# One step's drive loaded ahead of the coupling, shorter extra TensorE products in the fill, and the drain's products in another order

## The chip, the cores and the metric

The kernel runs on one core of one Trainium2 chip. The metric is the device time of one execution in microseconds (us). The times shown are the median of three runs with the lowest and the highest; one further execution was taken by the profiler.

## What is computed

A recurrence over 64 time steps (32 batch rows, 512 units, fourth-order Runge-Kutta) feeds a quantised feed-forward layer; its result is added to x, and an attention block and a last quantised layer follow.

```python
def _derivative(q, p, drive, coupling, bias):
    i_couple = jnp.tanh(q) @ coupling.T
    dq = q - q ** 3 / 3.0 - p + drive + i_couple + bias
    dp = EPSILON * (q + ALPHA - BETA * p)
# q, p: four stages of this per step, clipped to +-20; q of each step is kept
def bitlinear158(x, w):     # rows to 8 bits by their maximum, w to -1, 0, 1 by its mean magnitude
    ...
x = x + bitlinear158(gelu(bitlinear158(q_trace, w1)), w2)          # 512 -> 2048 -> 512
xn = rms_norm(x, g_norm) * (1 + scale) + shift                     # scale, shift = emb @ W_emb + b_emb
q, k, v = heads(xn @ W_qkv);  q, k = rms_norm per head             # 16 heads of 32
o = softmax(q k^T / sqrt(32)) v;  o = o + o @ W_out
x = x + fp8(o) @ fp8(weight) + bias                                # one scale for each tensor
```

## The kernel before

The recurrence is serial, and everything else is laid beside it. The 64 steps are 16 **groups** of 4 steps; a step has 4 stages, and one stage is one **slot**, so a group has 16 slots, 0 to 15, and the kernel's slots count on through the groups (slot 16 is slot 0 of group 1). Every engine has its own stream, written as `group(n, kind)` and walked slot by slot. In a slot, TensorE multiplies tanh(q) with the coupling (`couple`, 16 products 32x128, which the trace counts twice each: x32). In the slots of `LINEAR_ON_PE` it first adds the linear terms of the derivative (v in stage 0, lin later) by 4 products with the identity; in the others VectorE forms `rest` (`finish_rest`, L906) from the linear term and the cube. VectorE then adds the product to this (`new_state`, L936, two halves) and transposes it (L942), ScalarE takes the tanh (L704), and the next slot begins. GpSimd keeps p's terms in some slots (`beside_update`) and forms the small factors of the quantisation and of the head norms (`scales`, `head_factors`, L453 a power).

Beside the recurrence of group n runs the up part of group n-1 (`up_part`, gelu), the down part of group n-2 (`down_part`) and the projections to Q, K and V of n-2 and n-3 (`project`, 24 pieces of 4 products 32x256: 0 to 7 are Q, 8 to 15 K, 16 to 23 V, dealt to slots by `PRODUCTS`). Which parts a kind has is `parts(kind)`. Kinds 0, 1 and 2 are the **fill**, written out; kind 3 is the **loop** body, for groups 3 to 14; 15 is the last group with a recurrence; kinds 16, 17 and 18 are the **drain**: up, down and attention inputs in 16, down and attention inputs in 17, attention inputs alone in 18. After these come the attention over 16 pairs of batch rows, the output projection and the last product. The order within an engine is the order of the code: after `couple(s)` TensorE does that slot's `prepare`, down part, transposes, projections, head transposes and up part, as `group` lists them.

The fill also prepares the weights. ScalarE takes the magnitudes of w1 and w2 (L545, w1 in slots 6 to 9, w2 in 12 to 15) and later their signs (L551, slots 13 to 28), VectorE rounds (L784) and, in slots 28 to 31, turns the last layer's weight to fp8 (`wf_q`, L822). TensorE has an extra product in slots 0 to 14 and 28 to 34, `keep_warm` (L1157): the identity times the coupling, 128x512, whose result nobody reads. All TensorE products of this helper carry line L1150.

The loads: SP's queue carries the first state, the coupling (4 DMAs), the drive of group 1 (`load_drive(1)`, which holds until `drive_ready`, that is until GpSimd has added the bias to group 0's drive), w1 and the last weight wf, the gains, the condition, w2 and the rest, in this order. ScalarE's queue carries the bias and group 0's drive, 4 DMAs of 4 steps each. A `hold` is a wait with an empty instruction behind it.

## Time and profile before

| | us |
|---|---|
| median of 3 runs (lowest, highest) | 824.21 (823.78, 824.28) |
| the profiled execution | 824.85 |
| its span | 823.0 |
| TensorE busy | 781.2 (95% of the span) |
| VectorE busy | 675.6 (82%) |
| ScalarE busy | 494.1 (60%) |
| GpSimd busy | 264.2 (32%) |

The span runs from the first instruction to the last; 1.85 us of the execution lie around it. Busy shares are averages over stages of different kind: the fill ends near 175 us, the loop near 618, the drain near 672. Times in rows count from the start of the span. In a row of the timeline the bracket gives the idle time of that engine just before, and what ended it.

### The profile page before, as it was taken

The page shows a single profiled execution, that of the slowest core. Times are in us where ns is not written, and L with a number is a line of the kernel's source. Part 1 is how long each engine was busy: PE and PEld are TensorE (multiplying, and loading weights), DVE is VectorE, ACT ScalarE, POOL GpSimd, SP SyncE. Part 2 cuts the span into 40 slices and gives each one's busy share as a digit, 9 for nine tenths or more (in the row PEclk, how much of TensorE's full clock was granted, in tenths as well). Part 3 has the DMA queues.
Part 4 walks back from the last instruction along what each step waited for, and adds up shares of the span by engine and source line. Part 5 has one row for each costly group of instructions (what it writes and reads, how often), then busy time and mean ns, then how long its engine had stood idle before and what let it go on. Part 6 is the DMA issues. An engine that isn't in the chain of part 4 may idle for free.

```text
span 823.0 us, 47970 instructions
## 1 busy us (share of the span) xinstructions
PE 781.2 (95%) x18722; PEld 565.4 (69%) x18722; DVE 675.6 (82%) x2767; ACT 494.1 (60%) x1350; POOL 264.2 (32%) x435
## 2 busy tenths in 40 slices
PE   4978899999999999999999999999998999999986
PEld 2545566777777777777778777777774557888862
DVE  3789888999899998999999998999984227777757
ACT  1588665766676766766676766766667433332325
POOL 2002223443434253443444353443444431000000
PEclk9999999999999999999999999999999999999998
DMA  6954011111111011111111111111112214222105
GB/s 160 353 183 150 21 49 29 30 49 29 45 36 49 23 49 37 34 48 26 46 37 48 24 49 32 40 48 26 34 38 82 49 44 118 78 74 76 51 1 205
DMA packets 57745, 53.56 MB, mean 65 GB/s; under 512 B 10856, under 2 KB 44520, under 8 KB 57064
## 3 DMA queue, kind: packets, MB, share of 16 engines
q1 hardware_dynamic: 56868, 50.63, 20.8%
q8 instruction: 148, 2.42, 1.2%
q10 hardware_dynamic: 708, 0.33, 0.2%
q14 instruction: 21, 0.17, 0.1%
HBM read 34.15 MB, written 12.58 MB: 57 GB/s over the span
## 4 chain that ended last, share of the span: by engine, by line
PE 81%; DVE 6%; DMA 4%; ACT 2%; issue 2%; SPq 2%; POOL 1%; DVEq 0%; POOLq 0%; ACTq 0%
PE PS L1150 73%; DMA big<-in_w_T 3%; PE PS L1295 2%; PE PS L1349 2%; PE PS L1245 2%; PE PS L1266 1%; DMA W_c<-in_coupling_T 1%; PE PS L1374 1%; ACT wo L545 1%; POOL small L453 1%; DVE big L784 1%; DVE big L1135 1%; DMA x_tok<-in_x 1%; DVE W_x L1128 0%; DVE z L936 0%
## 5 line engine op out<-in xcount | busy, mean ns | idle before, releaser
L1150 PE MATMUL PS<-W_c,tanhT 128*32 128x128 f32 x8192 | 275.4, 275 | 22.3 <-DMA W_c<-in_coupling_T 11.5
L1150 PEld LDWEIGHTS PS<-W_c,tanhT 128*32 128x32 f32 x8192 | 223.3, 110 | 49.3 <-ACT tanhT L704 30.8
L1150 PE MATMUL PS<-W_x,arena 128*32 128x256 f32 (+1 forms) x3088 | 210.6, 381 | 1.4 <-ACT arena L627 1.4
L704 ACT ACTIVATE tanhT<-qT 128x64 f32<-128x64 f32 x510 | 102.2, 247 | 167.2 <-DVE qT L942 165.1
L1150 PEld LDWEIGHTS PS<-W_x,arena 128*32 128x32 f32 (+1 forms) x3088 | 98.0, 110 | 43.4 <-issue 2.2
L453 POOL TENSOR_TENSOR small<-small,minus_half 128x16 f32<-128x16 f32 x32 | 96.9, 3028 | 3.6 <-POOL small L449 2.0
L942 DVE STREAM_TRANSPOSE qT<-z 128x64 f32<-128x64 f32 x384 | 69.6, 218 | 0.0
L1150 PE MATMUL PS<-wo,r1T 128*32 128x512 bf16 x1024 | 67.2, 379 | 0.7 <-issue 0.4
L1150 PE MATMUL PS<-wo,arena 128*32 128x512 bf16 x1024 | 67.0, 379 | 0.0
L936 DVE SCALAR_TENSOR_TENSOR z<-PS,cubic 128x64 f32<-128x64 f32 x256 | 45.5, 219 | 23.6 <-PE PS L1150 20.7
L888 DVE SCALAR_TENSOR_TENSOR cubic<-sq,z 128x128 f32<-128x128 f32 x192 | 54.5, 284 | 12.0 <-ACT sq L538 11.9
L1150 PE MATMUL PS<-wo,W_c 128*128 128x256 f32 x256 | 62.3, 389 | 0.0
L538 ACT ACTIVATE sq<-z 128x128 f32<-128x128 f32 x192 | 56.4, 294 | 0.0
L608 ACT ACTIVATE arena<-arena,round_c,small 128x512 f32<-128x512 f32 x64 | 49.9, 805 | 4.4 <-POOL small L434 4.4
L1150 PEld LDWEIGHTS PS<-wo,W_c 128*128 128x128 f32 x256 | 46.3, 189 | 6.8
L476 POOL TENSOR_TENSOR p_b<-p_a,z 128x128 f32<-128x128 f32 x48 | 22.0, 458 | 90.3 <-DVE z L936 45.6
L595 ACT ACTIVATE arena<-PS,small 128x512 f32<-128x512 f32 x64 | 43.3, 678 | 7.4 <-PE PS L1150 6.7
L1150 PE MATMUL PS<-lin,ident 128*32 128x128 f32 x896 | 46.1, 274 | 0.8 <-DVE z L936 0.7
L481 POOL TENSOR_TENSOR p_c<-p_b,z 128x128 f32<-128x128 f32 x48 | 22.0, 459 | 75.3 <-PE PS L1150 38.3
L1150 PEld LDWEIGHTS PS<-wo,r1T 128*32 128x32 bf16 x1024 | 30.1, 97 | 22.2 <-issue 2.6
L1150 PEld LDWEIGHTS PS<-lin,ident 128*32 128x32 f32 x896 | 26.4, 109 | 27.1 <-issue 15.0
L954 DVE TENSOR_REDUCE small<-arena 128x1 f32<-128x512 f32 x64 | 43.3, 677 | 1.6 <-ACT arena L595 1.6
(151 smaller groups left out, 1373.1 us busy)
## 6 DMA issues: line engine op xcount, KB each, us to landing
big<-in_w_T SPq DMA_DIRECT2D x2, 4096.0 KB, 17.9
q_tok<-q_ring SPq DMA_DIRECT2D x256, 16.0 KB, 1.8
x_tok<-in_x SPq DMA_DIRECT2D x64, 64.0 KB, 2.0
x_dram<-x SPq DMA_DIRECT2D x64, 64.0 KB, 1.8
v_dram<-v_tok SPq DMA_DIRECT2D x64, 64.0 KB, 1.6
W_x<-v_dram SPq DMA_DIRECT2D x64, 64.0 KB, 2.2
big<-x_dram SPq DMA_DIRECT2D x16, 256.0 KB, 3.4
out_y<-big SPq DMA_DIRECT2D x16, 256.0 KB, 2.0
```

Source lines behind the costliest of these rows:

```text
L453: nc.gpsimd.tensor_tensor(rms_qk[:, hs], var_qk[:, hs], minus_half[:, :], ALU.pow).then_inc(S["qk_rms"], 1)
L476: nc.gpsimd.tensor_tensor(p_b[:, :], p_a[:, :], z[2][:, :], ALU.add).then_inc(S["p_b_ready"], 1)
L481: nc.gpsimd.tensor_tensor(p_c[:, :], p_b[:, :], z[3][:, :], ALU.add).then_inc(S["p_c_ready"], 1)
L538: nc.scalar.activation(sq[:, :], cur, ACT.Square, scale=SQUARE[stage]).then_inc(S["square_ready"], 1)
L595: nc.scalar.activation(h[:, N * c:N * c + N], ps_up[c % 2], ACT.Gelu, scale=k_q[5]).then_inc(S["gelu_done"], 1)
L608: nc.scalar.activation(hc, hc, ACT.Identity, scale=k_h[4], bias=round_c[:, :]).then_inc(S["h_rounded"], 1)
L704: nc.scalar.activation(tanhT[:, half(i)], qT[:, half(i)], ACT.Tanh, scale=(IN_SCALE[1:] + [1.0])[stage]).then_inc(S["tanh_ready"], 1)
L888: nc.vector.scalar_tensor_tensor(out=cubic[:, :], in0=sq[:, :], scalar=LIFT[stage], in1=cur, op0=ALU.subtract, op1=ALU.mult).then_inc(S["c ...
L936: nc.vector.scalar_tensor_tensor(out=new[:, half(i)], in0=ic[:, half(i)], scalar=OUT_SCALE[stage], in1=to[:, half(i)], op0=ALU.mult, op1=s ...
L942: nc.vector.transpose(qT[:, half(i)], new[:, half(i)]).then_inc(S["qT_ready"], 1)
L954: nc.vector.tensor_reduce(mx_h[:, c:c + 1], h[:, N * c:N * c + N], AX, ALU.max, apply_absolute_value=True).then_inc(S["h_absmax"], 1)
L1150: return nc.tensor.matmul(o, a, b, start=start, stop=stop)
```

## The change

1. **Loads.** ScalarE's queue brings only step 0's drive, in one DMA with its own semaphore. Steps 1 to 3 come on SP's queue right behind the coupling, and w1 and wf stand next, with group 1's drive behind them. GpSimd adds the bias to step 0 at once, and to steps 1 to 3 after slot 0.
2. **Linear terms.** In groups 0 and 1 every slot has its linear terms on TensorE: slots 0, 1, 9, 11, 14 and 15 get 4 products more, and VectorE's `rest` goes there, 12 in all.
3. **Extra products.** `keep_warm` is four products 32x256 in place of one of 128x512.
4. **Factors.** In `scales`, k[4] (the rounding factor) comes ahead of k[5]; rounding waits for one count less, gelu and the x1 addition wait for k[5] by a wait of their own. GpSimd's waits in `beside_update` stand in another order.
5. **Last weight.** The fp8 rounding moves from slots 28 to 31 to slots 0 to 3 of kind 17.
6. **Drain.** In kinds 16 and 17 the projections of slots 0 to 11 are dealt by `OLDER`, and kind 17's down part is one piece in slot 1. The squares of K's heads move from slot 4 to 8 in kind 17. K's head sums move from slot 5 to 10 in kind 17 and to 3 in kind 18, where Q's division is in slot 4.

```diff
--- before.py
+++ after.py
@@ -188,7 +188,7 @@
...
-        names = """ld_coupling ld_state ld_bias ld_w1 ld_w2 ld_emb ld_cond ld_bemb ld_gnorm ld_wqkv ld_gains
+        names = """ld_coupling ld_state ld_drive ld_bias ld_w1 ld_w2 ld_emb ld_cond ld_bemb ld_gnorm ld_wqkv ld_gains
             ld_wout ld_wf ld_bf drive_loaded x_loaded q_gathered x1_stored v_stored
@@ -255,13 +255,20 @@
...
+        LINEAR_ALL = 2
+
+        def linear_on_pe(kind, s):
+            return kind < LINEAR_ALL or s in LINEAR_ON_PE
+
...
             of_slots = [r for r in range(SLOTS) if r not in LINEAR_ON_PE]
-            return n * len(of_slots) + sum(r < s for r in of_slots)
+            if isinstance(n, int) and n < LINEAR_ALL:
+                return 0
+            return (n - LINEAR_ALL) * len(of_slots) + sum(r < s for r in of_slots)
@@ -305,10 +312,13 @@
...
-            load_drive(1)
+            for j in range(J):
+                sp.dma_start(drive_raw[B * j:B * j + B, 1:TS, :], x[:, 1:TS, NJ * j:NJ * j + NJ]
+                             ).then_inc(S["drive_loaded"], 16)
             sp.dma_start(w1_raw.rearrange("p (c n) -> p c n", c=KC),
...
             sp.dma_start(wf_raw[:, :, :], wf_T.rearrange("(c p) n -> p c n", p=P)).then_inc(S["ld_wf"], 16)
+            load_drive(1)
             for r in range(HR):
@@ -411,12 +421,16 @@
...
-            pool.wait_ge(S["drive_loaded"], 16 * J)
+            pool.wait_ge(S["ld_drive"], 16)
             nc.gpsimd.tensor_tensor(drive[:, 0, :], drive_raw[:, 0, :], bias_N[:, :], ALU.add
                                     ).then_inc(S["first_drive"], 1)
-            nc.gpsimd.tensor_tensor(drive[:, 1:TS, :], drive_raw[:, 1:TS, :],
-                                    bias_N[:, :].unsqueeze(1).broadcast_to([P, TS - 1, NJ]), ALU.add
-                                    ).then_inc(S["drive_ready"], 1)
+
+            def rest_of_first_drives():
+                pool.wait_ge(S["drive_loaded"], 16 * J)
+                pool.wait_ge(S["ic_ready"], 1)
+                nc.gpsimd.tensor_tensor(drive[:, 1:TS, :], drive_raw[:, 1:TS, :],
+                                        bias_N[:, :].unsqueeze(1).broadcast_to([P, TS - 1, NJ]), ALU.add
+                                        ).then_inc(S["drive_ready"], 1)
@@ -429,9 +443,9 @@
...
                 nc.gpsimd.tensor_tensor(k[3], k[2], minus_one[:, :], ALU.pow).then_inc(S[name], 1)
-                nc.gpsimd.tensor_scalar(k[5], k[2], 1.0 / 127, mean, ALU.mult, ALU.mult).then_inc(S[name], 1)
                 hold(pool, (name, base + 4))
                 nc.gpsimd.tensor_scalar(k[4], k[3], 127.0, k[1], ALU.mult, ALU.mult).then_inc(S[name], 1)
+                nc.gpsimd.tensor_scalar(k[5], k[2], 1.0 / 127, mean, ALU.mult, ALU.mult).then_inc(S[name], 1)
@@ -460,24 +474,28 @@
...
-                    if stage < 2 and s not in LINEAR_ON_PE:
-                        wait(pool, "rest_ready", rests_of(n, s + 1))
-                    else:
-                        wait(pool, ("lin3a_ready", "lin4a_ready", "lin4_ready", "v2_ready")[stage], step + 1 + stage // 3)
-                    wait(pool, "ic_ready", slot_of(n, s + 1))
                     if stage == 0:
...
                         wait(pool, "p_ready", step + 1)
-                        nc.gpsimd.tensor_tensor(p_a[:, :], p_st[:, :], q_ring[:, (t - 1) % TS, :], ALU.add
-                                                ).then_inc(S["p_a_ready"], 1)
                     elif stage == 1:
...
                         wait(pool, "state_ready", halves_of(n, s))
-                        nc.gpsimd.tensor_tensor(p_b[:, :], p_a[:, :], z[2][:, :], ALU.add).then_inc(S["p_b_ready"], 1)
                     elif stage == 2:
...
                         wait(pool, "p_rawed", step)
+                    wait(pool, "ic_ready", slot_of(n, s + 1))
+
+                    if stage < 2 and not linear_on_pe(kind, s):
+                        wait(pool, "rest_ready", rests_of(n, s + 1))
+                    else:
+                        wait(pool, ("lin3a_ready", "lin4a_ready", "lin4_ready", "v2_ready")[stage], step + 1 + stage // 3)
+                    if stage == 0:
+                        nc.gpsimd.tensor_tensor(p_a[:, :], p_st[:, :], q_ring[:, (t - 1) % TS, :], ALU.add
+                                                ).then_inc(S["p_a_ready"], 1)
+                    elif stage == 1:
+                        nc.gpsimd.tensor_tensor(p_b[:, :], p_a[:, :], z[2][:, :], ALU.add).then_inc(S["p_b_ready"], 1)
+                    elif stage == 2:
                         nc.gpsimd.tensor_tensor(p_c[:, :], p_b[:, :], z[3][:, :], ALU.add).then_inc(S["p_c_ready"], 1)
@@ -496,6 +514,8 @@
...
                         beside_update(s)
+                    if kind == 0 and s == 0:
+                        rest_of_first_drives()
@@ -526,9 +546,8 @@
...
                           ).then_inc(S["ld_bias"], 16)
-            for j in range(J):
-                act.dma_start(drive_raw[B * j:B * j + B, :, :], x[:, 0:TS, NJ * j:NJ * j + NJ]
-                              ).then_inc(S["drive_loaded"], 16)
+            act.dma_start(drive_raw[:, 0, :], x[:, 0, :].rearrange("b (j n) -> j b n", j=J)
+                          ).then_inc(S["ld_drive"], 16)
             for i in range(2):
@@ -576,7 +595,7 @@
...
                 def round_q():
-                    wait(act, "q_scale", at(n, 1, 6, 6))
+                    wait(act, "q_scale", at(n, 1, 6, 5))
                     wait(act, "r1T_ps", at(n, 1, 1, 0))
@@ -590,6 +609,7 @@
...
                     wait(act, "hT_ps", at(n, 1, 2, 0))
+                    wait(act, "q_scale", at(n, 1, 6, 6))
                     if kind == 1:
@@ -603,7 +623,7 @@
...
                 def round_h(level, c):
-                    wait(act, "h_scale", at(n, level, 6, 6))
+                    wait(act, "h_scale", at(n, level, 6, 5))
                     hc = h[:, N * c:N * c + N]
@@ -663,7 +683,7 @@
...
                         square_qk(0)
-                    if att and s == 4:
+                    if att and s == (8 if kind == G + 1 else 4):
                         square_qk(1)
@@ -816,12 +836,6 @@
...
                     round_weight(1, s - 12 - PIECES)
-                if 28 <= s < 28 + KC:
-                    if s == 28:
-                        dve.wait_ge(S["wf_step"], KC + 4)
-                    nc.vector.tensor_scalar(wf_q[:, s - 28, :], wf_raw[:, s - 28, :], wf_scale, None, ALU.mult,
-                                            saturate=False).then_inc(S["wf_step"], 1)
-
                 if s == 23:
@@ -837,6 +851,11 @@
...
                     nc.vector.tensor_scalar(gain_q[:, :], gain_q[:, :], float(D) ** -0.5, None, ALU.mult).then_inc(S["gains_ready"], 1)
+
+            def quantise_last_weight(c):
+                dve.wait_ge(S["wf_step"], KC + 4)
+                nc.vector.tensor_scalar(wf_q[:, c, :], wf_raw[:, c, :], wf_scale, None, ALU.mult, saturate=False
+                                        ).then_inc(S["wf_step"], 1)
@@ -898,7 +917,7 @@
...
                                                 ).then_inc(S["p_ready"], 1)
-                    if s in LINEAR_ON_PE:
+                    if linear_on_pe(kind, s):
                         return
@@ -924,7 +943,7 @@
...
                     t, stage = divmod(s, STAGES)
-                    if s in LINEAR_ON_PE:
+                    if linear_on_pe(kind, s):
                         wait(dve, "cubic_ready", slot_of(n, s + 1))
@@ -963,6 +982,7 @@
...
                     wait(dve, "down_ready", at(n, 2, 1, 1))
+                    wait(dve, "h_scale", at(n, 2, 6, 6))
                     wait(dve, "x_loaded", at(n, 2, 64, 64))
@@ -1009,6 +1029,9 @@
...
                         prepare(SLOTS * kind + s)
+                    if kind == G + 1 and s < KC:
+
+                        quantise_last_weight(s)
                     if up and s == 13:
@@ -1016,7 +1039,7 @@
...
                         head_norm(0)
-                    if att and s == 5:
+                    if att and s == {G + 1: 10, G + 2: 3}.get(kind, 5):
                         head_sums(1)
@@ -1154,7 +1177,8 @@
...
-                mm(PS[:, 7, :], ident[:, :], W_c[:, 0, :], True, True)
+                for cols in COLUMNS:
+                    mm(PS[cols, 7, 0:2 * P], ident[:, cols], W_c[:, 0, 0:2 * P], True, True)
@@ -1192,12 +1216,16 @@
...
+            OLDER = {G: {0: (10, 12), 1: (12, 15), 3: (15, 18), 4: (18, 21), 5: (21, 24)},
+                     G + 1: {0: (10, 12), 6: (12, 15), 7: (15, 18), 8: (18, 21), 9: (21, 24)}}
+            DOWN_LAST = {1: (0, FC)}
+
             def group(n, kind):
...
                     t, stage = divmod(s, STAGES)
-                    if s in LINEAR_ON_PE:
+                    if linear_on_pe(kind, s):
                         linear, name = ((v1, "v1_ready"), (lin2, "lin2_ready"), (lin3, "lin3_ready"), (lin4, "lin4_ready"))[stage]
@@ -1208,7 +1236,7 @@
...
                             m = mm(ic[B * j:B * j + B, :], tanhT[:, B * c:B * c + B], W_c[:, c, NJ * j:NJ * j + NJ],
-                                   c == 0 and s not in LINEAR_ON_PE, c == KC - 1)
+                                   c == 0 and not linear_on_pe(kind, s), c == KC - 1)
                     m.then_inc(S["ic_ready"], 1)
@@ -1251,9 +1279,9 @@
...
                         wait(pe, "hT0_ready", at(n, 2, 1, 1))
-                    if first == FC // 2:
-                        wait(pe, "hT1_ready", at(n, 2, 1, 1))
                     for c in range(first, end):
+                        if c == FC // 2:
+                            wait(pe, "hT1_ready", at(n, 2, 1, 1))
                         for cols in COLUMNS:
@@ -1300,12 +1328,14 @@
...
                         prepare(SLOTS * kind + s)
-                    if down and s in DOWN:
-                        down_part(*DOWN[s])
+                    downs = DOWN_LAST if kind == G + 1 else DOWN
+                    if down and s in downs:
+                        down_part(*downs[s])
                     if up and s == 5:
                         transpose_r1()
-                    if s in PRODUCTS and (down if s >= 12 else att):
-                        for k in range(*PRODUCTS[s]):
+                    products = OLDER.get(kind, PRODUCTS) if s < 12 else PRODUCTS
+                    if s in products and (down if s >= 12 else att):
+                        for k in range(*products[s]):
                             project(2 if s >= 12 else 3, k)
...
```

TensorE at its start, before (`L1150` is the product helper, the waits in brackets are semaphores):

```order
L1150 MATMUL PS<-W_c,tanhT 32x128 [waits tanh_ready,ld_coupling,consts_ready]
L1150 MATMUL PS<-W_c,tanhT 32x128 x7
L1150 MATMUL PS<-W_c,tanhT 32x128 [waits tanh_ready]
L1150 MATMUL PS<-W_c,tanhT 32x128 x7
L1150 MATMUL PS<-W_c,ident 128x512
```

And after the change, where the helper's line is L1173:

```order
L1173 MATMUL PS<-v,ident 32x128 [waits v1_ready,ld_coupling,consts_ready]
L1173 MATMUL PS<-v,ident 32x128 x3
L1173 MATMUL PS<-W_c,tanhT 32x128 [waits tanh_ready]
L1173 MATMUL PS<-W_c,tanhT 32x128 x7
L1173 MATMUL PS<-W_c,tanhT 32x128 [waits tanh_ready]
L1173 MATMUL PS<-W_c,tanhT 32x128 x7
L1173 MATMUL PS<-W_c,ident 32x256 x4
```

Four products of v stand ahead of the first coupling, and the first instruction waits for v; the extra product is four short ones.

SP's queue at its start, before (`arena` holds the drive, `big` the raw w1, `q_ring` the first state):

```order
L295 DMA q_ring<-in_cond 128x1x128
L297 DMA W_c<-in_coupling_T 32x4x512 x4
L305 DMA arena<-in_x 32x4x128 [waits drive_ready]
L305 DMA arena<-in_x 32x4x128 x3
L309 DMA big<-in_w1_T 128x4x2048
L311 DMA wf_raw<-in_wf_T 128x4x512
```

And after:

```order
L302 DMA q_ring<-in_cond 128x1x128
L304 DMA W_c<-in_coupling_T 32x4x512 x4
L316 DMA arena<-in_x 32x3x128 x4
L318 DMA big<-in_w1_T 128x4x2048
L320 DMA wf_raw<-in_wf_T 128x4x512
L312 DMA arena<-in_x 32x4x128 [waits drive_ready]
L312 DMA arena<-in_x 32x4x128 x3
```

Three steps of group 0's drive have come in behind the coupling, and w1 and wf now stand ahead of the load that waits for GpSimd.

VectorE at the end of kind 17 and in kind 18, before (`L992` is a head sum, `L999` a head division, `L1050` the first maximum of the attention):

```order
L979 SCALAR_TENSOR_TENSOR x<-x,small,arena 128x512 [waits x2_scaled,x1_rms]
L999 TENSOR_TENSOR qk_n<-PS,small 128x512 [waits qkT_ps,qk_rms]
L992 TENSOR_REDUCE small<-arena 128x16 [waits qk_var,qk_squared]
L999 TENSOR_TENSOR qk_n<-PS,small 128x512 [waits qkT_ps,qk_rms]
L992 TENSOR_REDUCE small<-arena 128x16 [waits qk_var,qk_squared]
L999 TENSOR_TENSOR qk_n<-PS,small 128x512 [waits qkT_ps,qk_rms]
L1050 TENSOR_REDUCE row_max<-PS 128x16 [waits logits_ready]
```

And after (`L1012` is the sum, `L1019` the division, `L1073` the maximum):

```order
L999 SCALAR_TENSOR_TENSOR x<-x,small,arena 128x512 [waits x2_scaled,x1_rms]
L1012 TENSOR_REDUCE small<-arena 128x16 [waits qk_var,qk_squared]
L1019 TENSOR_TENSOR qk_n<-PS,small 128x512 [waits qkT_ps,qk_rms]
L1012 TENSOR_REDUCE small<-arena 128x16 [waits qk_var,qk_squared] x2
L1019 TENSOR_TENSOR qk_n<-PS,small 128x512 [waits qkT_ps,qk_rms] x2
L1073 TENSOR_REDUCE row_max<-PS 128x16 [waits logits_ready]
```

K's last sum, which stood between the two last divisions, now stands ahead of both.

## Rows read from the trace of the kernel before

**Rows 1.** From the page: the span and the number of instructions.

```profile
span 823.0 us, 47970 instructions
```

**Rows 2.** Chain that ended last, first 70 us: start, duration, what was waited for.

```profile
15.01 0.43 SPq L309
...
22.12 21.86 DMA big<-in_w_T
```

**Rows 3.** DMA queues until 14 us: packets, MB, share of 16 engines (q1 SP's, q10 ScalarE's).

```profile
q1 hardware_dynamic: 708, 1.11, 38.4%
q10 hardware_dynamic: 708, 0.33, 12.8%
```

**Rows 4.** Timeline, fill: start, duration, engine, line, operation, out<-in, [idle before].

```profile
11.45 1.93 PE L1150 MATMUL PS<-W_c,tanhT 128*32 128x128 f32 x32 [11.45 <-DMA W_c<-in_coupling_T]
...
12.28 1.19 DVE L759 SCALAR_TENSOR_TENSOR v<-p_st,arena 128x128 f32<-128x128 f32 x2 [5.95 <-POOL arena L415]
...
14.20 0.28 DVE L906 SCALAR_TENSOR_TENSOR rest<-v,cubic 128x128 f32<-128x128 f32 x1
...
15.05 0.40 ACT L704 ACTIVATE tanhT<-qT 128x64 f32<-128x64 f32 x2 [8.32 <-DVE qT L942]
...
17.61 0.40 ACT L704 ACTIVATE tanhT<-qT 128x64 f32<-128x64 f32 x2 [1.96 <-DVE qT L942]
...
18.15 1.06 PE L1150 MATMUL PS<-W_c,tanhT 128*32 128x128 f32 x32
...
19.14 1.12 PE L1150 MATMUL PS<-W_c,ident 128*128 128x512 f32 x2
...
19.89 0.40 ACT L704 ACTIVATE tanhT<-qT 128x64 f32<-128x64 f32 x2 [1.67 <-DVE qT L942]
...
61.05 0.40 ACT L704 ACTIVATE tanhT<-qT 128x64 f32<-128x64 f32 x2 [1.11 <-DVE qT L942]
...
63.11 0.40 ACT L704 ACTIVATE tanhT<-qT 128x64 f32<-128x64 f32 x2 [0.42 <-DVE qT L942]
```

**Rows 5.** Timeline, magnitudes of w1 and w2 (both loads have the name in_w_T).

```profile
28.97 1.91 ACT L545 ACTIVATE wo<-big 128x2048 bf16<-128x2048 f32 x1 [1.62 <-DMA big<-in_w_T]
...
44.06 1.91 ACT L545 ACTIVATE wo<-big 128x2048 bf16<-128x2048 f32 x1 [1.07 <-DMA big<-in_w_T]
```

**Rows 6.** Windows: us, busy PE, PEld, DVE, ACT, POOL, PEclk, DMA share, GB/s.

```profile
18.00:20.00 2.00, 2.00 (x42) 1.24 (x42) 1.35 (x8) 0.33 (x3) 0.00 (x0) 1.00 1.01 426
88.00:90.00 2.00, 1.95 (x40) 1.79 (x40) 2.00 (x9) 1.64 (x4) 0.00 (x0) 0.52 0.03 8
200.00:600.00 400.00, 400.00 (x10840) 301.48 (x10832) 367.48 (x1706) 274.44 (x838) 168.04 (x271) 1.00 0.15 39
```

**Rows 7.** Timeline, end of group 1 and first slots of group 2.

```profile
88.43 1.98 PE L1150 MATMUL PS<-W_c,tanhT 128*32 128x128 f32 x32
...
94.72 0.50 DVE L822 TENSOR_SCALAR wf_q<-wf_raw,small 128x512 fp8e4<-128x512 bf16 x1
...
98.80 0.40 ACT L704 ACTIVATE tanhT<-qT 128x64 f32<-128x64 f32 x2 [0.32 <-DVE qT L942]
...
108.93 0.40 ACT L704 ACTIVATE tanhT<-qT 128x64 f32<-128x64 f32 x2 [0.92 <-DVE qT L942]
```

**Rows 8.** Timeline, drain.

```profile
633.10 0.69 ACT L595 ACTIVATE arena<-PS,small 128x512 f32<-128x512 f32 x1 [0.43 <-PE PS L1150]
...
644.55 2.10 ACT L614 ACTIVATE arena<-PS,unlift 128x1024 bf16<-128x1024 f16 x2
...
648.18 0.60 PE L1150 MATMUL PS<-W_x,arena 128*32 128x256 f32 x8
...
662.21 2.91 POOL L453 TENSOR_TENSOR small<-small,minus_half 128x16 f32<-128x16 f32 x1
...
665.76 0.68 DVE L992 TENSOR_REDUCE small<-arena 128x16 f32<-128x512 f32 x1
...
670.60 0.66 PE L1295 MATMUL PS<-ident,qk_n 128*128 128x128 f32 x4 [0.71 <-DVE qk_n L999]
```

## Prediction

> **What bounds the kernel now.** I read the page first, then the window table, the chain and the timeline. The profiled execution is 824.85 us, 823.0 of it span [rows 1]; it lies 0.64 above the median of the three runs, 824.21. From 200 to 600 us TensorE is busy 400.00 of 400.00 us at a granted clock of 1.00 [rows 6]. So in the loop of groups 3 to 14 only TensorE's own work counts, and the change leaves that alone: the same products stand in each of its slots. What can be won lies in the fill (groups 0 to 2) and in the drain. In the fill the measure is the distance from one tanh to the next, one per slot. The reader is to see in the timeline that slots 2 and 3 are 2.28 us apart (17.61 to 19.89), where slots 18 and 19 are 2.06 (61.05 to 63.11) [rows 4]: TensorE's extra product of 512 columns, 1.12 us, stands ahead of the coupling of the next slot. Two slots wait for a DMA instead: ScalarE 1.62 us for w1 at 28.97 and 1.07 us for w2 at 44.06 [rows 5], and the chain that ended last runs through that second landing [rows 2].
>
> **Start, slots 0 and 1.** Now the coupling lands at 11.45, its products take 1.93 us, but VectorE forms v only from 12.28, since GpSimd waits for four steps' drive; then `rest` at 14.20, and the next tanh at 15.05 [rows 4]. After the change one small DMA on ScalarE's queue brings one step, and the other three stand behind the coupling on SP's. So v exists when the coupling lands, and TensorE adds it: 4 products beside 16 (recorded x32), so a quarter of 1.93, 0.48. Until 14 us ScalarE's queue holds 12.8% of the DMA engines' time and SP's 38.4% [rows 3]; of the 0.33 MB on it 0.20 go, 60% of a quarter of the work or 15% of some 6 us: the coupling lands 0.9 earlier, at 10.55. The products end at 10.55 + 0.48 + 1.93 = 12.96, and from their end to tanh are about 0.4 with the first half ahead of the second: tanh near 13.3, 1.75 earlier. Slot 1 gives some back: a linear term (0.27 by a quarter of the later 1.06, up to 0.48) and a start nearer behind the extra product, about 0.5 in all. **1.2**. Bounds: 0.5 if the coupling lands where it did, 2.0 if slot 1 pays nothing.
>
> The Trainium skill says, in "DMA: Bandwidth & Descriptors" (section Queues, rings and completion order), that each DMA engine takes turns between the queue rows that have work, a packet at a time. By that rule the drive on ScalarE's queue delays a coupling that was issued beside it, and taking three quarters of it away brings the landing forward; the shares of the two queues above agree with both at work at once, and no row here tells by how much the one slows the other.
>
> **Shorter extra product.** One product of 128x512 becomes four of 32x256. The nearest row is four products of that shape in the projection (recorded x8), 0.60 us [rows 8]; the old one is 1.12 [rows 4]. So 0.52 off TensorE's queue where it is late. But a slot cannot go under 2.06 [rows 4], where VectorE and ScalarE follow on each other. Slots 2 to 5: 4 x (2.28 - 2.06) = 0.88, less a little for granularity: **0.84**. Slot 11, which also loses a `rest`: **0.2**. In the slots where ScalarE takes magnitudes or signs of a weight (6 to 9, 12 to 15), ScalarE sets the distance, and I cost it at nothing.
>
> **Weights.** w1 is issued at 15.01, behind the loads that wait for GpSimd's bias addition, and lands 13.96 later at 28.97 [rows 2, 5]. After the change it is issued behind the coupling and the three steps, before these have landed, and its data start near 11. At the 426 GB/s of the window table [rows 6] its 4.19 MB take 9.8 us: landed near 21. ScalarE wants it at 27.35 less 2.04 won so far, 25.3. Gain **1.62**, with 4 us to spare. w2 is issued at 22.12 and lands 21.86 later [rows 2]; ScalarE wanted it at 42.99, and will want it at 42.99 - 1.2 - 0.84 - 1.62 - 0.2 = 39.1. Its issue does not move (it stands behind the moved drive load, whose wait ends about a microsecond later, since GpSimd's addition now follows slot 0, and two issues fewer): some 22.3. Three prices for its transfer: 9.8 at full rate, 13.96 as w1, 21.86 as now: it lands at 32.1, 36.3 or 44.2. What lay ahead of it in the queue (w1 and wf) is now gone before it is issued, where it was half to come, so I take w1's price or some 2 us more: in time, and the wait is gone: **1.07**. Sum of the start: 1.2 + 0.84 + 0.2 + 1.62 + 1.07 = **4.9**.
>
> **Groups 1 and 2.** Slots 17, 25 and 27 lose `rest` (0.28 [rows 4]) in front of the addition that ends the slot, for 0.43 us of TensorE that is idle there: 3 x 0.2 = **0.6**. Slots 28 to 31, 88.43 to 98.80: a coupling of 1.98 us at a granted clock of 0.52, the long extra product in each, and the fp8 rounding of the last weight (0.50 at 94.72) on VectorE [rows 6, 7]. The rounding moves to group 17, where VectorE has the head sums and divisions of one pair and the x1 row and waits for TensorE and GpSimd between them: nothing, and 0.5 if one lands ahead of a division. These four would give 4 x 0.52 = 2.1 at most from the product; VectorE's own work keeps part: **1.2** (0.55 for slot 28, where the product too runs slowly, 0.4 and 0.25 behind it). Slots 32 to 35, 98.80 to 108.93, are 10.13 us or 2.53 a slot [rows 7], against 8.24 for four at 2.06: at most 1.9, of which the transposes of the hidden rows (TensorE work that stays) keep some: **1.55**. Together **3.35**. The low clock at 88.43 is kept.
>
> **Loop.** The order of the two factors (k[4] first), the later wait of gelu and of the x1 addition, and GpSimd's waits in another order move ends on ScalarE and GpSimd by fractions of a microsecond, all beside a TensorE that is never idle [rows 6]: nothing. Behind the added waits stand ScalarE's gelu and VectorE's later terms; the factor they wait for is one GpSimd instruction after the one waited for before. If that cover is gone somewhere, 12 groups x at most 0.2 = 2.4 either way.
>
> **Drain.** Group 16: the up products are no longer split by projections; ScalarE's wait of 0.43 at 633.10 [rows 8] goes: **0.5**, with the small ones around it. Group 17: the down products begin right behind the second transposes, but `hT0` leaves ScalarE only half way through the 2.10 us at 644.55 [rows 8]; the projections that filled this now come later: TensorE idle 0.3 to 0.45, **-0.4**. Group 18: K's head sums, at 665.76, stand behind Q's division, and this waits for a GpSimd power from 662.21 to 665.12 [rows 8]. K's own power would follow at some 666.9. With the sums ahead, K's power need only wait for GpSimd to finish Q's, and can start 0.9 or more earlier, near 666.0. K's transposes at 670.60 waited 0.71 for their division [rows 8]; such an advance removes that: **0.7**. Net **0.8** (0.2 if the power starts no earlier, 1.3 if group 17 loses nothing).
>
> **Sum.** 4.9 + 3.35 + 0.8 = 9.05: 815.8 for a profiled execution, **815.2** at the median (0.64 lower).
>
> **Rivals.** (A) w2 still lands near 44.2, because its time from issue to landing, and not the queue ahead of it, is what 21.86 measures. For it: issue does not move, and 21.86 is twice what its size needs at 426 GB/s. Against: w1's 13.96. Then tanh 12 stands where it stood, the 4.9 are lost, and 4.15 remain: 820.05. (B) The fill falls to its floor everywhere: slots 32 to 35 give 1.9, slots 28 to 31 2.1, the start 2.0 instead of 1.2: 2.1 more than I sum, 813.1. (C) The change hardly acts, since something that no row shows (the first packets, the loop's head) keeps the old times: within 1.6 of before. (D) Slower: less work in the extra products lets TensorE's clock fall. The mechanism shows at 88.43: behind stretches in which TensorE waited for ScalarE, the clock was granted at 0.52, the lower of its levels (1.2 against 2.4 GHz), and a coupling took 1.98 us against 1.06 [rows 4, 6, 7]. If it stays there in the slots that have the shorter product, each PE-bound one pays 0.92: 14 of them (2 to 5, 10 to 12, 28 to 34) 12.9, and the ScalarE-bound 6 to 9 some 2.4, 15.3 in all; less 9.05 that is 6.2 slower, 830.4. It decides from ten slots on. Against: with 0.43 + 1.06 + 0.60 of work in a slot of 2.06 TensorE has no idle time to speak of, and between 18 and 20 us, with the old product, it is busy 2.00 of 2.00 at 1.00 [rows 6].
>
> The Trainium skill, in "TensorE: Matmul & The Clock Gate" (section What's actually happening), says that the clock is granted by how busy the array has been, and falls after idle stretches. By that rule D needs idle time in the slots, not short products as such; the row at 88.43, behind slots with one coupling each, agrees.
>
> **Chances.** Forecast (813.8 to 817.5) 0.62; A 0.18; B 0.10; C 0.05; D 0.05. The range reaches from B's side, with the bounds of the drain, to A: 812.5 to 820.3. About 0.2% (1.65 us) is what a measurement of this kernel can tell from no change. Faster by more 0.90, within 0.05, slower 0.05.
>
> **What would show it.** Right: first coupling products behind four of v, second tanh near 13.3; the magnitudes of w1 and w2 without a DMA ahead of them; tanh 12 some 4.9 earlier; distances of 2.06 to 2.1 in slots 2 to 5 and near 2.2 in 32 to 35; the loop's group period unchanged; an idle piece of 0.3 to 0.45 ahead of group 17's down products; no wait ahead of group 18's second transposes of K. Wrong: ScalarE idle ahead of w2's magnitudes (A), a granted clock of 0.5 in the first 110 us outside 88 to 90 (D), or new gaps of TensorE in the loop.

## The result and the profile after

Eleven runs of either kernel: 819.61 us after (816.28 to 822.66), 826.01 before (823.78 to 827.97), ratio 0.9923, 95% interval 0.9902 to 0.9944. On the 824.21 that the forecast started from this is 6.4 us less (4.6 to 8.1), 817.9; the forecast was 9.0 less. With 817.9 the range of the forecast (812.5 to 820.3) holds, but not the narrower one (813.8 to 817.5) that it gave a chance of 0.62. The profiled executions are 824.85 and 817.11 us, spans 823.0 and 815.2: 7.8 apart. The profile shows more than the medians, since the profiled run of after was one of its quickest; why runs differ so much stands below.

The tanh rows divide the 7.8. Tanh k is the one that begins slot k, so tanh 1 is the second one; slot k lasts from tanh k to tanh k+1:

| stretch (start of tanh) | before | after | won | forecast |
|---|---|---|---|---|
| to tanh 2 | 17.61 | 19.11 | -1.50 | 1.2 |
| slots 2 to 5 | 9.13 | 8.32 | 0.81 | 0.84 |
| slot 6 (w1) | 4.14 | 2.41 | 1.73 | 1.62 |
| slots 7 to 11 | 11.51 | 11.57 | -0.06 | 0.2 |
| slot 12 (w2) | 3.59 | 2.90 | 0.69 | 1.07 |
| slots 13 to 27 | 42.12 | 41.71 | 0.41 | 0.6 |
| slots 28 to 31 | 10.70 | 9.44 | 1.26 | 1.2 |
| slots 32 to 35 | 10.13 | 8.60 | 1.53 | 1.55 |
| tanh 36 to the last | 507.66 | 505.70 | 1.96 | 0 |
| last tanh to the end | 206.41 | 205.44 | 0.97 | 0.8 |

The DMA queues of after until 14 us, the view of [rows 3]:

```profile
q1 hardware_dynamic: 1273, 2.27, 79.3%
q10 hardware_dynamic: 264, 0.13, 4.4%
```

SP's queue holds twice the share that it had: w1 is already on it. The timeline of after's first 30 us, the view of [rows 4]:

```profile
9.01 0.49 DVE L779 SCALAR_TENSOR_TENSOR v<-p_st,arena 128x128 f32<-128x128 f32 x2 [3.19 <-POOL arena L425]
...
13.14 0.66 PE L1173 MATMUL PS<-v,ident 128*32 128x128 f32 x8 [13.14 <-DMA W_c<-in_coupling_T]
...
13.54 1.96 PE L1173 MATMUL PS<-W_c,tanhT 128*32 128x128 f32 x32
...
16.17 0.40 ACT L724 ACTIVATE tanhT<-qT 128x64 f32<-128x64 f32 x2 [9.95 <-DVE qT L961]
...
16.53 1.91 PE L1173 MATMUL PS<-W_c,tanhT 128*32 128x128 f32 x32
...
19.11 0.40 ACT L724 ACTIVATE tanhT<-qT 128x64 f32<-128x64 f32 x2 [2.34 <-DVE qT L961]
...
20.32 0.61 PE L1173 MATMUL PS<-W_c,ident 128*32 128x256 f32 x8
...
21.18 0.40 ACT L724 ACTIVATE tanhT<-qT 128x64 f32<-128x64 f32 x2 [1.47 <-DVE qT L961]
...
27.94 1.89 ACT L564 ACTIVATE wo<-big 128x2048 bf16<-128x2048 f32 x1
```

v is formed from 9.01 to 9.50, where it was formed from 12.28 to 13.47, but the coupling lands at 13.14 instead of 11.45, and everything waits for it. Slot 2 then takes 2.07 (19.11 to 21.18); the extra product at 20.32 takes 0.61. The magnitudes of w1 at 27.94 wait for nothing ([rows 5] had 1.62), and nor do those of w2, but TensorE has an idle piece of 0.57 beside them that is put down to issue:

```profile
42.15 1.90 ACT L564 ACTIVATE wo<-big 128x2048 bf16<-128x2048 f32 x1
...
42.93 0.73 PE L1173 MATMUL PS<-W_c,tanhT 128*32 128x128 f32 x17 [0.57 <-issue]
```

The end of the fill and the drain, the views of [rows 7] and [rows 8]:

```profile
95.46 0.40 ACT L724 ACTIVATE tanhT<-qT 128x64 f32<-128x64 f32 x2
...
104.06 0.40 ACT L724 ACTIVATE tanhT<-qT 128x64 f32<-128x64 f32 x2 [0.17 <-DVE qT L961]
```

```profile
630.47 2.37 PE L1173 MATMUL PS<-W_x,arena 128*32 128x256 f32 x40 [2.38 <-ACT arena L647]
...
638.59 3.64 PE L1173 MATMUL PS<-wo,arena 128*32 128x512 bf16 x64 [0.46 <-ACT arena L634]
...
655.50 2.91 POOL L467 TENSOR_TENSOR small<-small,minus_half 128x16 f32<-128x16 f32 x1
...
657.79 0.69 DVE L1012 TENSOR_REDUCE small<-arena 128x16 f32<-128x512 f32 x1 [2.77 <-ACT arena L653]
658.44 0.69 DVE L1019 TENSOR_TENSOR qk_n<-PS,small 128x512 f32<-128x512 f32 x1
...
658.96 2.90 POOL L467 TENSOR_TENSOR small<-small,minus_half 128x16 f32<-128x16 f32 x1
...
663.02 0.60 PE L1323 MATMUL PS<-ident,qk_n 128*128 128x128 f32 x4
```

From 95.46 to 104.06 four slots take 8.60. In the drain TensorE waits 2.38 for the x2 rows in group 16 and 0.46 for `hT0` ahead of the down products of group 17. K's sum (657.79) now stands ahead of Q's division (658.44), K's power starts 0.55 behind the end of Q's, and K's transposes no longer wait for GpSimd.

### The profile page after: what moved, and what is told of

It reads as the page before. It is cut to its first block and busy times, and to the rows that moved or that the text cites. A ratio compares the mean times of both kernels' runs of the same rounds, so it can differ in the third digit from the quotient of the medians.

```text
span 815.2 us, 48430 instructions
## 1 busy us (share of the span) xinstructions
PE 771.6 (95%) x18950; PEld 568.4 (70%) x18950; DVE 669.9 (82%) x2755; ACT 493.7 (61%) x1350; POOL 260.5 (32%) x435
## 3 DMA queue, kind: packets, MB, share of 16 engines
HBM read 34.15 MB, written 12.58 MB: 57 GB/s over the span
## 5 line engine op out<-in xcount | busy, mean ns | idle before, releaser
L1173 PE MATMUL PS<-W_c,tanhT 128*32 128x128 f32 x8192 | 276.2, 275 | 6.3 <-ACT tanhT L724 5.4
L1173 PEld LDWEIGHTS PS<-W_c,tanhT 128*32 128x32 f32 x8192 | 223.5, 111 | 28.7 <-ACT tanhT L724 20.7
L1173 PE MATMUL PS<-W_x,arena 128*32 128x256 f32 (+1 forms) x3088 | 209.1, 381 | 3.2 <-ACT arena L647 3.2
L1173 PEld LDWEIGHTS PS<-W_x,arena 128*32 128x32 f32 (+1 forms) x3088 | 98.4, 110 | 45.2 <-ACT arena L647 3.7
L955 DVE SCALAR_TENSOR_TENSOR z<-PS,cubic 128x64 f32<-128x64 f32 x272 | 48.9, 220 | 31.8 <-PE PS L1173 26.1
L1173 PE MATMUL PS<-wo,r1T 128*32 128x512 bf16 x1024 | 67.0, 379 | 0.5 <-DVE x L988 0.3
L1173 PE MATMUL PS<-wo,arena 128*32 128x512 bf16 x1024 | 66.5, 379 | 0.5 <-ACT arena L634 0.5
L1173 PE MATMUL PS<-wo,W_c 128*128 128x256 f32 x256 | 62.3, 389 | 0.0
L1173 PE MATMUL PS<-lin,ident 128*32 128x128 f32 x976 | 51.1, 277 | 4.6 <-DVE z L955 4.5
L1173 PEld LDWEIGHTS PS<-wo,W_c 128*128 128x128 f32 x256 | 46.3, 190 | 6.8
L1173 PEld LDWEIGHTS PS<-lin,ident 128*32 128x32 f32 x976 | 28.7, 110 | 31.9 <-issue 18.1
L439 POOL TENSOR_SCALAR small<-small 128x1 f32<-128x1 f32 x32 | 9.0, 281 | 114.9 <-DVE small L981 86.4
L1173 PEld LDWEIGHTS PS<-wo,r1T 128*32 128x32 bf16 x1024 | 29.9, 97 | 22.2 <-issue 1.6
L732 ACT ACTIVATE W_x<-W_x 128x1024 f32<-128x1024 f32 x16 | 16.9, 1057 | 45.8 <-DVE W_x L1077 45.8
```

The costliest lines, as they stand in the source:

```text
L732: nc.scalar.activation(expo[m], expo[m], ACT.Exp).then_inc(S["exp_ready"], 1)
L955: nc.vector.scalar_tensor_tensor(out=new[:, half(i)], in0=ic[:, half(i)], scalar=OUT_SCALE[stage], in1=to[:, half(i)], op0=ALU.mult, op1=s ...
L1173: return nc.tensor.matmul(o, a, b, start=start, stop=stop)
```

## The experiments

In what follows, each kernel differs from the changed one only by what is named. A ratio is that of the medians to the kernel before, as above (the changed kernel's is 0.9923, 0.9902 to 0.9944). Kernels without a ratio ran once, under the profiler, and are read by their rows alone.

**What held the coupling back.** The first kernel:

```diff
+            hold(sp, ("ld_coupling", 16 * J))
             sp.dma_start(w1_raw.rearrange("p (c n) -> p c n", c=KC),
```

> The changed kernel, but SP's queue waits until the coupling has landed before it issues w1 (and wf behind it). Theory T1: in the changed kernel the packets of w1, 8 KB each, run among the coupling's last ones from 8 us on, and this moved its landing from 11.45 to 13.14. Then the coupling lands at 10.5 to 11.5 here, the second tanh comes near 14.2 instead of 16.17, w1 lands before 26, and the whole is 1.7 to 2 us faster than the changed kernel (a profiled span near 813.4). Theory T2: the late landing comes from the three steps' drive on SP's own queue, or from the single drive DMA on ScalarE's; then the coupling still lands at 12.5 or later and nothing is won.

The second has the same line one statement higher, ahead of the drive of steps 1 to 3.

> The changed kernel, but SP's queue waits for the coupling's landing before it issues the drive of steps 1 to 3, w1 and wf. T1 (w1's packets alone delay the coupling): the same landing as with only w1 and wf held, within 0.3. T2 (the 512-byte packets of the three steps delay it too, or alone): it lands another 0.5 to 1.5 earlier, near 10, and the second tanh comes near 13.2. The three steps are needed only near 20 us and cost nothing in either case.

The timeline of the first:

```profile
9.07 0.49 DVE L780 SCALAR_TENSOR_TENSOR v<-p_st,arena 128x128 f32<-128x128 f32 x2 [3.22 <-POOL arena L426]
...
11.56 0.66 PE L1174 MATMUL PS<-v,ident 128*32 128x128 f32 x8 [11.56 <-DMA W_c<-in_coupling_T]
...
11.96 1.97 PE L1174 MATMUL PS<-W_c,tanhT 128*32 128x128 f32 x32
...
14.59 0.40 ACT L725 ACTIVATE tanhT<-qT 128x64 f32<-128x64 f32 x2 [8.34 <-DVE qT L962]
...
36.15 0.42 PE L1174 MATMUL PS<-W_c,ident 128*32 128x256 f32 x3 [1.97 <-issue]
```

The coupling lands at 11.56, in the second kernel at 11.44. The other profiles agree: it lands at 12.58 to 13.44 in the seven kernels without the hold and at 11.44 to 11.89 in the six with it. So w1's packets cost 1.6 us, and the three steps' drive nothing (T1). But 11.5 is also where it landed before the change: taking most of ScalarE's share away did not bring it forward at all. The first kernel's ratio is 0.9899 (0.9882 to 0.9915), the second's 0.9917 (0.9900 to 0.9935); both intervals overlap that of the changed kernel, so the 1.6 us are shown by the rows and not by the total, and the first one's span was 816.1 for the 813.4 expected. At tanh 36 the first is 1.1 ahead of the changed kernel, the second 1.7 behind: both lose time in slots 4 to 12 to the idle pieces called issue, of which the row at 36.15 is one (1.97).

**Extra product.** The old product in the changed kernel:

```diff
-                for cols in COLUMNS:
-                    mm(PS[cols, 7, 0:2 * P], ident[:, cols], W_c[:, 0, 0:2 * P], True, True)
+                mm(PS[:, 7, :], ident[:, :], W_c[:, 0, :], True, True)
```

> The changed kernel with the extra product of one 128x512 as before. If the price of 0.52 per late slot holds, slots 2 to 5 go back from 2.08 to about 2.28 each, or to more since slot 5 and others have no more room (0.8 in all), slots 28 to 35 lose 1.5 to 2.5, and the profiled span is 2.5 to 3.5 us longer, 818 to 819. If the gain of these slots came from the vanished `rest` and fp8 rounding instead, slots 28 to 35 stay within 1 us of the changed kernel's 18.04.

Slots 2 to 5 take 2.28 to 2.29 again (0.8 in all), slots 28 to 31 8.92 and 32 to 35 10.40, against 9.44 and 8.60: span 817.5, 2.3 longer where 2.5 to 3.5 were expected. In slots 32 to 35 the short product is worth 1.8, or 0.45 a slot. Slots 28 to 31 were quicker than in after because no stretch at a low clock fell there. The first kernel above has none there either, and with the short product it takes 8.77: at the upper clock the product is worth 0.15 in these four slots. Before the change they took 10.70 with the low clock, after it 9.44, with it too. So most of the gain there came from the vanished `rest` and the fp8 rounding, or from what the product costs at the low clock; no run separates these.

**Factors, and GpSimd's waits.** The old order of k[4] and k[5] with the old waits:

```diff
+                nc.gpsimd.tensor_scalar(k[5], k[2], 1.0 / 127, mean, ALU.mult, ALU.mult).then_inc(S[name], 1)
                 hold(pool, (name, base + 4))
                 nc.gpsimd.tensor_scalar(k[4], k[3], 127.0, k[1], ALU.mult, ALU.mult).then_inc(S[name], 1)
-                nc.gpsimd.tensor_scalar(k[5], k[2], 1.0 / 127, mean, ALU.mult, ALU.mult).then_inc(S[name], 1)
...
-                    wait(act, "q_scale", at(n, 1, 6, 6))
...
-                    wait(dve, "h_scale", at(n, 2, 6, 6))
```

> The changed kernel with the two factors in the old order and the old waits of rounding, gelu and x1 addition (part 4 of the change undone, apart from GpSimd's waits in beside_update). The loop's period fell from 37.14 to 36.98 a group, which was not forecast. Theory T3: rounding starts one GpSimd instruction earlier and this is the 0.16; then the period is 37.14 again and the span about 1.8 us longer. Theory T4: the gain comes from the other order of waits on GpSimd or from the loop's different phase; then it stays 36.98.

The old order of the waits in `beside_update`, ahead of the branches on the stage:

```diff
+                    if stage < 2 and not linear_on_pe(kind, s):
+                        wait(pool, "rest_ready", rests_of(n, s + 1))
+                    else:
+                        wait(pool, ("lin3a_ready", "lin4a_ready", "lin4_ready", "v2_ready")[stage], step + 1 + stage // 3)
+                    wait(pool, "ic_ready", slot_of(n, s + 1))
                     if stage == 0:
...
```

> The changed kernel with GpSimd's waits in beside_update in the old order. With the old order of the factors the loop's period stayed at 36.98 a group, against 37.14 before the change. If the order of the waits on GpSimd is what shortened it, the period is 37.14 again from group 4 on and the last tanh comes 1.5 to 1.8 later, counted from group 2. If it is neither (only both together, or the added waits of gelu), it stays at 36.98.

Tanh rows one loop group apart, of before, of after, and of the kernel with GpSimd's old waits:

```profile
507.54 0.40 ACT L704 ACTIVATE tanhT<-qT 128x64 f32<-128x64 f32 x2 [0.17 <-DVE qT L942]
...
544.68 0.40 ACT L704 ACTIVATE tanhT<-qT 128x64 f32<-128x64 f32 x2 [0.16 <-DVE qT L942]
```

```profile
500.96 0.40 ACT L724 ACTIVATE tanhT<-qT 128x64 f32<-128x64 f32 x2 [0.17 <-DVE qT L961]
...
537.94 0.40 ACT L724 ACTIVATE tanhT<-qT 128x64 f32<-128x64 f32 x2 [0.17 <-DVE qT L961]
```

```profile
502.48 0.41 ACT L720 ACTIVATE tanhT<-qT 128x64 f32<-128x64 f32 x2 [0.16 <-DVE qT L957]
...
539.60 0.40 ACT L720 ACTIVATE tanhT<-qT 128x64 f32<-128x64 f32 x2 [0.17 <-DVE qT L957]
```

37.14, 36.98 and 37.12 us. With the old factors it is 36.98. So of the 0.16 a group 0.14 comes from the order of GpSimd's waits. From tanh 48 to the last it takes 480.69, 478.67 and 480.37 us, so the waits are worth 1.7 of 2.0 there (from tanh 36 on 1.4 of the 1.96 that the forecast put at nothing), though a window of 400 us shows TensorE busy 400.00 in both kernels. The loop's time does not show in TensorE's busy time, whose ends are modelled. What in a slot becomes shorter is left open; of a group's slots, slot 7 changes most (median 2.55 before, 2.39 after, 2.53 with GpSimd's old waits).

The kernel with the old factors shows something else. Up to tanh 17 its work is the changed kernel's, instruction by instruction, yet from tanh 3 to tanh 12 it takes 24.86 us against 20.23. Its TensorE rows:

```profile
23.83 0.52 PE L1171 MATMUL PS<-W_c,tanhT 128*32 128x128 f32 x10 [0.77 <-issue]
...
38.69 0.42 PE L1171 MATMUL PS<-W_c,ident 128*32 128x256 f32 x3 [2.10 <-issue]
```

Idle pieces of this kind (0.77, 0.40 and 2.10) make 3.3 of the 4.6 us; most of the rest falls in slots 10 and 11, where the granted clock is at its lower level from 39.7 to 43.1, right behind the piece of 2.10.

**First couplings.** TensorE works while the coupling is on its way:

```diff
+            for _ in range(18):
+                nc.tensor.matmul(PS[:, 7, 0:P], ident[:, :], ident[:, :], start=True, stop=True)
             pe.wait_ge(S["ld_coupling"], 16 * J)
```

> As the kernel whose SP queue holds w1 until the coupling has landed (landing 11.56, second tanh 14.59), and TensorE multiplies the identity with itself 18 times (128x128) while the coupling is on its way. Theory T5: the first couplings last 1.97 us because TensorE has only just begun to work and its clock is still at the lower level, though the rows print a granted clock of 1.00 there. Then the products of v take 0.43 instead of 0.66, the first coupling 1.06 to 1.1 instead of 1.97, the second 1.08 instead of 1.29, the second tanh comes near 13.7 and the third near 15.8 instead of 16.92: 1.1 us won. Theory T6: they last longer because their operands have just come in by DMA; then nothing changes.

The windows of this kernel (us, busy PE, PEld, DVE, ACT, POOL, PEclk, DMA share, GB/s):

```profile
8.00:11.00 3.00, 1.20 (x10) 1.01 (x9) 1.30 (x6) 0.00 (x0) 0.45 (x1) 1.00 0.48 97
11.00:14.00 3.00, 2.36 (x44) 2.17 (x48) 0.00 (x0) 0.00 (x0) 0.00 (x0) 0.58 0.48 100
```

```profile
12.07 1.93 PE L1174 MATMUL PS<-W_c,tanhT 128*32 128x128 f32 x32
```

The 18 products (this kernel has the hold ahead of w1 as well) end at 9.2, TensorE is idle for 2.4, and the granted clock falls to 0.50 for most of 11 to 14. The first coupling takes 1.93, here under a printed 0.50, and 1.97 without the 18 products, under a printed 1.00; tanh 1 comes at 14.68, so nothing is won (ratio 0.9922, 0.9902 to 0.9941). The low clock is thus enough to explain 1.93, but these products are too few to keep it up; 28 are in the next kernel, with the hold ahead of w1 and an extra product of one instruction (below):

> Three things together on the changed kernel: SP's queue holds w1 until the coupling has landed; the extra product is one of 128x256; and TensorE multiplies the identity with itself 28 times before the coupling lands (with 18 it ended at 9.2, the granted clock rose at 8.05 and fell again at 11). If T5 holds, TensorE is now busy to about 11.4, the clock stays up, the first coupling takes 1.08 and the second tanh comes near 13.6 instead of 14.6. If T7 holds, no idle time of issue over 0.3 follows. Together 2.5 to 4 us below the changed kernel: ratio 0.987 to 0.989 and a profiled span of 811.5 to 813.5. Rival: 28 products end after the landing and give back what they win; then the second tanh stays at 14.5.

```profile
2.07 8.94 PE L1178 MATMUL PS<-ident 128*128 128x128 f32 x56 [2.07 <-POOL ident_h L418]
...
11.71 0.42 PE L1174 MATMUL PS<-v,ident 128*32 128x128 f32 x8 [0.71 <-DMA W_c<-in_coupling_T]
...
11.96 1.06 PE L1174 MATMUL PS<-W_c,tanhT 128*32 128x128 f32 x32
...
13.69 0.40 ACT L725 ACTIVATE tanhT<-qT 128x64 f32<-128x64 f32 x2 [7.43 <-DVE qT L962]
...
42.55 1.91 ACT L565 ACTIVATE wo<-big 128x2048 bf16<-128x2048 f32 x1 [2.70 <-DMA big<-in_w_T]
```

Now v takes 0.42, the coupling 1.06 and tanh 1 comes at 13.69, 0.9 earlier, though the coupling has just landed as before: T5 holds and T6 falls. The time was the clock's (1.2 instead of 2.4 GHz), and in every kernel that does not have TensorE busy beforehand the rows print 1.00 over it. But w2 is now late, by 2.70 (the hold moved its issue from 24.46 to 26.81): what is won at the start is given back in slot 12 (5.44 us). Idle pieces called issue of 0.40 and 0.51 are there too, against what T7 says. The ratio 0.9914 (0.9898 to 0.9930) and the span 814.5 miss what was expected of the three together.

**Linear terms in the first two slots.** `rest` there, as before, on top of the hold ahead of w1:

```diff
-            return kind < LINEAR_ALL or s in LINEAR_ON_PE
+            return (kind < LINEAR_ALL and not (kind == 0 and s < 2)) or s in LINEAR_ON_PE
...
```

> As the kernel whose SP queue holds w1 until the coupling has landed, but slots 0 and 1 of group 0 take their linear terms by VectorE's `rest`, as before the change. VectorE has v at 9.6 and nothing else to do until the coupling's products end, so the 0.66 us of v's products leave the path: second tanh near 14.1 instead of 14.59, if linear terms on TensorE cost their own duration. If they are hidden (the clock or the weights' loading decides), it stays at 14.6.

Landing 11.89, tanh 1 14.49: 2.60 between them, against 3.03 with v's products (11.56 and 14.59). The distance is 3.03 or 3.04 in all ten profiles that have v's products and no 28 products ahead of them. The products cost 0.43 on the path, not the 0.66 that they last, but the later landing of this run hid it in the time itself, and it takes 0.10 longer in slot 1. In the kernel before, the same distance was 3.60.

**Drain.** K's sum behind Q's division in group 18:

```diff
-                    if att and s == {G + 1: 10, G + 2: 3}.get(kind, 5):
+                    if att and s == {G + 1: 10}.get(kind, 5):
```

> The changed kernel with the last head sum of K behind Q's division again, as before (group 18). If that swap is worth what was forecast, TensorE waits 0.7 again ahead of K's second transposes and the first row maximum of the attention comes 0.7 later counted from the last tanh of the recurrence (56.4 instead of 55.67). Rival: the other parts of the drain gave the gain, and it stays at 55.7.

```profile
658.52 0.69 DVE L1019 TENSOR_TENSOR qk_n<-PS,small 128x512 f32<-128x512 f32 x1 [3.42 <-POOL small L467]
659.12 0.68 DVE L1012 TENSOR_REDUCE small<-arena 128x16 f32<-128x512 f32 x1
...
663.97 0.66 PE L1323 MATMUL PS<-ident,qk_n 128*128 128x128 f32 x4 [0.71 <-DVE qk_n L1019]
```

The wait of 0.71 is back and the first row maximum comes 56.6 behind the last tanh instead of 55.67: the swap is worth 0.9. Group 17 as before:

```diff
-                     G + 1: {0: (10, 12), 6: (12, 15), 7: (15, 18), 8: (18, 21), 9: (21, 24)}}
+                     }
...
-                    downs = DOWN_LAST if kind == G + 1 else DOWN
+                    downs = DOWN
...
-                    if att and s == (8 if kind == G + 1 else 4):
+                    if att and s == 4:
...
-                    if att and s == {G + 1: 10, G + 2: 3}.get(kind, 5):
+                    if att and s == {G + 2: 3}.get(kind, 5):
```

> The changed kernel with group 17 dealt as before (down part in four pieces between the projections, squares and sums of K in their old slots), group 16 and group 18 as changed. The forecast had this part at a loss of 0.4: then the wait of 0.46 ahead of the down products goes, and the first row maximum comes 0.3 to 0.5 earlier counted from the last tanh. If the dealing is worth something, it comes later.

No row of the down products waits. From K's transposes of group 16 to the first row maximum it takes 32.44, the changed kernel 32.67: the new dealing of group 17 loses 0.23. (Counted from the last tanh the maximum comes later, 57.17 behind it, since this kernel is slower ahead of that stretch, as the next rows show.) Over the same stretch the kernel before takes 33.10. So in the drain the change won 0.38 up to K's transposes of group 16 (23.38 to 23.00 from the last tanh), 0.66 by the swap of K's sum (33.10 to 32.44; the 0.9 above was measured with the new dealing of group 17, which leaves it more), and lost 0.23: 0.81 in all, and 0.82 are measured from the last tanh to the first row maximum.

**Group 16 and the clock.** The projections behind the x2 rows, now in the first experiment's kernel, and the window around them:

```profile
629.24 4.00 PE L1174 MATMUL PS<-W_x,arena 128*32 128x256 f32 x40 [2.38 <-ACT arena L648]
```

```profile
629.00:634.00 5.00, 4.76 (x48) 2.31 (x52) 1.35 (x3) 0.81 (x3) 2.47 (x6) 0.66 0.35 92
```

The 40 products behind the wait of 2.38 take 4.00 us instead of 2.37, at a granted clock of 0.66 over 629 to 634. Before the change this wait was 0.72 (at 637.67), the 40 products took 2.37, and the clock stayed up. Of the thirteen profiles with the new group 16 eight have the clock down there, and in them 6.4 to 7.0 us pass between the transposes of x2 and of K, against 5.3 to 5.5 in the five others. The changed kernel's own profile is one of the five. The Trainium skill, in "TensorE: Matmul & The Clock Gate" (section Why this matters for your kernels), advises against long idle gaps of TensorE between bursts of products. The traces agree in direction: the change had made this gap three times as long, and the clock fell behind it in eight profiles and held in five.

**Idle pieces called issue.** One product of 128x256 for four of 32x256:

```diff
-                for cols in COLUMNS:
-                    mm(PS[cols, 7, 0:2 * P], ident[:, cols], W_c[:, 0, 0:2 * P], True, True)
+                mm(PS[:, 7, 0:2 * P], ident[:, :], W_c[:, 0, 0:2 * P], True, True)
```

> The changed kernel with the extra product as one of 128x256 in place of four of 32x256: the same columns, three instructions fewer in each of 22 slots. Theory T7: in the fill TensorE's instructions come in by DMA in blocks of 16 KB, beside the weights, and the changed kernel's longer stream runs dry (idle of 0.24 to 2.10 us put down to issue between 20 and 51 us in all kernels with the four products, none in the kernel before and none with the one long product). Then these idle pieces go or stay under 0.3, slot 12 takes 2.62 instead of 2.90, slots 2 to 5 keep 2.08, and the median is 0.5 to 2 us below the changed kernel's ratio (0.990 or less against 0.9923). Rival: the stalls come from the linear terms or from chance; then they stay.

It takes 0.70, slots 2 to 4 keep 2.06 to 2.12, but slots 8 and 11 have idle pieces of 0.83 and 0.93 (3.25 and 3.30 us). T7 falls in one half: the number of instructions in the extra product does not decide. Ratio 0.9916 (0.9894 to 0.9939).

The other half, that TensorE waits for instructions, the kept traces show. TensorE's instructions come in by DMA as well; the page of the changed kernel has

```profile
q8 instruction: 150, 2.46, 1.3%
```

That is 16 KB a packet and one packet for some 256 of TensorE's entries in the trace (38,384 entries, products, weight loads and its sequencer's, for 150 packets). Number these entries from the start: the one that ends an idle piece of issue is number 193 or 194 above a whole multiple of 256, in all 30 pieces up to 51 us and in every kernel alike, whatever products it has. And each piece ends 1.2 to 1.7 us behind the end of one such packet. So TensorE has used up one packet's instructions and the next one comes late. With the weights' loads running (408 GB/s over 39 to 43 us in the changed kernel) a packet starts up to 5.8 us after TensorE has gone over to the 256 entries ahead of its own, and takes 1.1. An estimate from this (5.8, 1.1 and the 1.2 to 1.7 above): 256 entries that last under some 8.5 us can run dry. Between 18 and 43 us they last 5.6 to 6.5 us in the changed kernel (idle pieces included) and 6.9 to 8.7 before the change; there, and in the one profile with the long product (6.9 to 8.2), no packet was late. Why it is late in one place in one run and in another in the next is open.

**w2 behind w1.** The last kernel takes the one with three edits and moves w2's load from behind the gains:

```diff
             sp.dma_start(w1_raw.rearrange("p (c n) -> p c n", c=KC),
                          w1_T.rearrange("(c p) n -> p c n", p=P)).then_inc(S["ld_w1"], 16)
+            sp.dma_start(w2_raw.rearrange("p (c n) -> p c n", c=FC),
+                         w2_T.rearrange("(c p) n -> p c n", p=P)).then_inc(S["ld_w2"], 16)
             sp.dma_start(wf_raw[:, :, :], wf_T.rearrange("(c p) n -> p c n", p=P)).then_inc(S["ld_wf"], 16)
```

> As the kernel with the three things together (w1 held until the coupling has landed, one product of 128x256, 28 identity products), and w2 is issued right behind w1, ahead of wf, the next drive and the gains. There w2 was issued at 26.81 and landed at 42.55, with ScalarE waiting 2.70 for it. Theory T8: w2's landing is set by its place in the queue. Then it lands near 33, the wait goes, tanh 16 comes 2.5 earlier (52.2 instead of 54.73) and the median ratio falls by 0.003, to 0.988 or 0.989. Rival: both weights at once keep the DMA engines full from 12 to 33 us, TensorE's instructions come late more often there, and slots 3 to 11 lose what slot 12 wins.

```profile
12.65 14.48 SPq L323 DMA_DIRECT2D wf_raw<-in_wf_T  x1
...
38.48 0.69 DVE L814 TENSOR_REDUCE small<-wf_raw 128x1 f32<-128x512 bf16 x1 [11.63 <-DMA wf_raw<-in_wf_T]
```

T8 holds for w2: it lands at 36.3 (33 was expected) instead of 42.5, and slot 12 takes 2.63 instead of 5.44. But wf, which stands behind it, is wanted in slot 7: VectorE waits 11.63 for it, slot 7 takes 13.26, and the clock is low from 32.4 to 46.1. Ratio 1.0026 (1.0015 to 1.0037) where 0.988 or 0.989 was expected. It says nothing against w2 ahead of the gains alone, which was not tried.

## Why the prediction was right, and where it was not

The range (812.5 to 820.3) held and the direction did; the size was too large by 2.7 us, a miss that lies outside the ratio's interval. In the profile the miss is smaller, 7.8 for 9.05, and partly by luck: the start missed by 2.7, the other terms of the fill and the drain fell 0.5 short together, and the loop, put at nothing, gave 1.96. By its own steps:

- **Start**, the step that failed. "The coupling lands 0.9 earlier, at 10.55" rested on the share of ScalarE's queue, and "w1's data start near 11" on the belief that it stands behind the coupling. It landed 1.7 later than before, since w1's packets were served among the coupling's last ones; and with these away it lands where it did. The Trainium skill's section Queues, rings and completion order (in "DMA: Bandwidth & Descriptors") says that a DMA engine takes the descriptors of a ring in order, but that data descriptors carry no barrier, so that a later one may finish ahead of an earlier one. The trace agrees that a later load does not wait for an earlier one to land: w1's first packets start between 8 and 9 us, four us ahead of the coupling's landing, and cost it the 1.6 that the hold gave back. By what path the one slows the other no row tells. From 1.2 forecast to -1.5 measured is 2.7. The prediction's sentence that thinning ScalarE's queue brings the landing forward is not borne out: with w1 held the coupling landed at 11.44 to 11.89, before the change at 11.45. The first products' slowness, taken over from the row as given, was the clock and could be bought off.
- **Shorter extra product**: 0.84 and 1.55 against 0.81 and 1.53. The method, late slots times what they have above 2.06, was good in slots 2 to 5 and 32 to 35. Slot 11 gave nothing.
- **Weights**: w1 1.62 against 1.73. For w2 the wait went as forecast, and rival A did not come, but by luck. Its issue did move, from 22.12 to 24.46, behind a drive load that waited until 17.18 instead of 13.23; it then took 15.6 us, near the price chosen, and landed at 40.06. The forecast had ScalarE want it at 39.1. By an estimate from these rows ScalarE would have waited some 0.9 with the start that was expected, since the issue is no earlier where the coupling lands earlier (24.62 for a landing at 12.58, in the kernel with the old factors). In the kernel with the quickest start (tanh 12 at 39.02) w2 was the limit. 0.69 instead of 1.07, with the idle piece of 0.57 in it: in kernels without one, slot 12 takes 2.63, a gain of 0.96.
- **Groups 1 and 2**: 0.65 won at slots 17, 25 and 27, but slot 18 lost 0.23. Slots 28 to 31 gave 1.26 for 1.2, but the forecast drew this from the shorter product, and where the clock is up this is worth 0.15 there: the number is right, the cause given for it is not shown.
- **Loop**: forecast nothing, 1.96 won, 1.4 to 1.7 of it by GpSimd's waits. A busy share of 100% was read as proof that only TensorE's work counts. It is not, when the ends are modelled.
- **Drain**: 0.8 against 0.82 up to the attention, by parts 0.5 against 0.38 (group 16), 0.7 against 0.66 (K's sums), -0.4 against -0.23 (group 17). The other 0.15 of the table's 0.97 lies behind, in the attention, which the change leaves alone. That the longer wait in group 16 would put the clock at risk was not seen: 0.9 to 1.7 us in eight of thirteen profiles.
- **Rivals**: D, a low clock through the fill, did not come. In 12 to 110 us after has one stretch at 0.5, at 86 to 90, as before.
- **Signs**: "tanh 12 some 4.9 earlier" was a slip, for w2's 1.07 falls in slot 12 itself: by the forecast's terms it is 3.9 at tanh 12 and 4.9 at tanh 13. Measured are 1.0 and 1.7.

The gap between the profile (7.8) and the medians (6.4) has candidates seen above in kernels with the same code: idle pieces of issue in 20 to 51 us (up to 4.6 us from tanh 3 to 12, with the low clock behind one of them), the clock in group 16 (0.9 to 1.7), and the attention, where the clock fell in one profile (the kernel with K's sum behind, 667 to 670; 151.8 us from the first row maximum to the end against 149.2 to 150.7 in the others). The timed runs have no trace, but a mean granted clock: of the changed kernel's eleven the three with the shortest spans (814.4 to 815.7) have 0.997 to 0.999, and three of the four above 819 (820.2 to 820.6) have 0.990 to 0.994. The fourth (819.6) has 0.997, so the clock is not the whole of it.

## What to carry to other kernels

A queue does not finish its transfers one after another: here a large load issued behind a small urgent one moved its landing by 1.6 us, and a wait for the urgent one's landing ahead of the large issue gave this back. Such a wait costs nothing as long as the large load and those behind it have slack; w2, a later load in the same queue, came 2.70 late once the start was quick. A slot-by-slot comparison of one row that occurs once a slot (here the tanh) sizes an edit better than busy shares, and shows gains that a busy share of 100% hides. It also shows when a term comes out right for another cause, if a variant undoes that term alone. An edit that lets TensorE run ahead into a longer wait can pay for it twice, by the wait and by the clock behind it.

## What the hardware did that was not expected

- The granted clock of the rows is 1.00 from the start of the span until its first change is recorded (at 18.3 in the changed kernel). There the first two couplings take 1.96 and 1.91, in the kernel with 28 identity products 1.06 and 1.08, so the rows' 1.00 was not the clock that TensorE had.
- TensorE runs out of instructions while the weights load: idle pieces of 0.17 to 2.10 us between 19 and 51 us, put down to issue, in all profiles of the changed start but the one with the long extra product, and not before the change. In two of them the clock fell behind a piece of 2.1 (39.7 and 35.4 us).
- SP's issue of a DMA takes 0.3 to 0.9 us in the first 20 us of the changed kernel. Behind w2 it took 4.87 and 4.02 (at 25.02 and 29.93), and behind w1 and w2 together, 8 MB, 14.48 in the last kernel.
